# A MetaFormer block on one core: first dilation by halves, the third convolution by row groups

## The diff under test

The buffer of zero-padded third weights (`W3Z`) and what fills it go away; the third convolution multiplies the 32 rows of one image alone, for all four images in each half, image 3 into banks 4 and 5. Its channel sums come from two ACT passes with a running sum, those of images 0 to 2 from DVE as before; one chain then serves all four images, and image 3 is convolved again into banks 0 and 1 for its normalized output. The normalized outputs and residual sums of images 0 and 1 go by halves, both residuals on DVE; those of images 2 and 3 go to POOL. The first dilation runs by halves (rows 0 to 16, then 17 to 31, of its inputs), and the matmuls of the undilated branch stand behind the turned logits. Ten of the `keep_busy` matmuls go.

```diff
-        Y3_BANK = (0, 2, 6, 0)
+        Y3_BANK = (0, 2, 6, 4)
+        Y3_AGAIN = 0
 ...
+        ROWS_OF = ((0, RH + DILS[0]), (RH + DILS[0], HH))
 ...
@@ gpsimd
-            for t in (XD, XP[0], XP[1], WCB, W2B, W3Z):
+            for t in (XD, XP[0], XP[1], WCB, W2B):
 ...
-            s = slice(HW, 2 * HW)
-            pool.wait_ge(r3_done, 2)
-            nc.gpsimd.tensor_tensor(X[:, s], X[:, s], R3[:, 1, :], ALU.add).then_inc(x1_done[1], 1)
             for b in range(B // 2):
                 token_variance(b)
+                s = slice((b + 2) * HW, (b + 3) * HW)
+                pool.wait_ge(r3_done, 2 * (b + 3))
+                nc.gpsimd.tensor_tensor(X[:, s], X[:, s], R3[:, b + 2, :], ALU.add).then_inc(x1_done[b + 2], 2)
@@ scalar
             act.wait_ge(gaff_done, 1)
             act.wait_ge(zero_done, 3)
-            inner = (slice(PAD, PAD + HH), slice(PAD, PAD + WW))
-            nc.scalar.activation(XD[(slice(None),) + inner], plane(Z[:, :]), ACT.Relu,
-                                 bias=aff[:, 5:6], scale=aff[:, 4:5]).then_inc(xd_done, 1)
             r = HI[1]
-            nc.scalar.activation(XP[1][(r,) + inner], plane(Z[r, :]), ACT.Relu,
-                                 bias=aff[r, 7:8], scale=aff[r, 6:7]).then_inc(xh_done, 1)
+            for a, b in ROWS_OF:
+                inner = (slice(PAD + a, PAD + b), slice(PAD, PAD + WW))
+                nc.scalar.activation(XD[(slice(None),) + inner], plane(Z[:, :])[:, a:b, :], ACT.Relu,
+                                     bias=aff[:, 5:6], scale=aff[:, 4:5]).then_inc(xd_done, 1)
+                nc.scalar.activation(XP[1][(r,) + inner], plane(Z[r, :])[:, a:b, :], ACT.Relu,
+                                     bias=aff[r, 7:8], scale=aff[r, 6:7]).then_inc(xh_done, 1)
 
             def evacuate_logits(d):
-                act.wait_ge(logit_done, d + 1)
                 if d >= 2:
                     act.wait_ge(tlog_done, d - 1)
                 for h in range(2):
+                    if d == 0 and h == 0:
+                        act.wait_ge(upper_logit_done, 1)
+                    else:
+                        act.wait_ge(logit_done, d + 1)
                     nc.scalar.activation(LOG[:, d % 2, h * HALF:(h + 1) * HALF], PS[:, h, :],
                                          ACT.Copy, scale=1.0 / (SX * SW)).then_inc(log_done, 1)
 
             def exponential(d):
 ...
             def evacuate_filters(d):
-                act.wait_ge(ft_done, d + 1)
-                nc.scalar.activation(FT[0:8 * KK, d, :], PS[0:8 * KK, 5, :].bitcast(F16), ACT.Copy).then_inc(ftc_done, 1)
+                parts = [(ft_done, ftc_done, 5, slice(0, HW))]
+                if d == 0:
+                    parts = [(upper_ft_done, upper_ftc_done, 5, slice(0, HALF)),
+                             (ft_done, ftc_done, LOWER_FILTERS_BANK, slice(HALF, HW))]
+                for turned_, copied, b, s in parts:
+                    act.wait_ge(turned_, d + 1)
+                    nc.scalar.activation(FT[0:8 * KK, d, s], PS[0:8 * KK, b, :].bitcast(F16)[:, s], ACT.Copy).then_inc(copied, 1)
 ...
             act.wait_ge(gn2a_done, 1)
-            nc.scalar.activation(Y2[:, :], banks2(6), ACT.Relu, bias=aff[:, 5:6], scale=aff[:, 4:5]).then_inc(y2_done, 1)
-
-            def relu3(images):
-
-                part = slice(images[0], images[-1] + 1)
-                act.wait_ge(gn3v_done, images[-1] + 1)
-                inverse_std(mv3[:, 5, part], mv3[:, 4, part], gn3s_done)
-                act.wait_ge(gn3a_done, images[-1] + 1)
-                for b in images:
-                    nc.scalar.activation(R3[:, b, :], banks2(Y3_BANK[b]), ACT.Relu,
-                                         bias=mv3[:, 8, b:b + 1], scale=mv3[:, 7, b:b + 1]).then_inc(r3_done, 1)
+            for h in range(2):
+                nc.scalar.activation(Y2[:, h * HALF:(h + 1) * HALF], bank(6 + h), ACT.Relu,
+                                     bias=aff[:, 5:6], scale=aff[:, 4:5]).then_inc(y2_done, 1)
+
+            last = B - 1
+            act.wait_ge(y3_done, 2 * B)
+            nc.scalar.activation(R3[:, 2, :], banks2(Y3_BANK[last]), ACT.Copy, scale=1.0 / HW,
+                                 accum_out=mv3[:, 0, last:B]).then_inc(last_stats_done, 1)
+            nc.scalar.activation(R3[:, 3, :], banks2(Y3_BANK[last]), ACT.Square, scale=HW ** -0.5,
+                                 accum_out=mv3[:, 1, last:B]).then_inc(last_stats_done, 1)
+            act.wait_ge(gn3v_done, 1)
+            inverse_std(mv3[:, 5, :], mv3[:, 4, :], gn3s_done)
+            act.wait_ge(gn3a_done, 1)
+
+            def relu3(b, halves):
+
+                if b == B - 1:
+                    act.wait_ge(y3_done, 2 * B + 2)
+                n = HW // halves
+                y3 = banks2(Y3_AGAIN if b == B - 1 else Y3_BANK[b])
+                for h in range(halves):
+                    nc.scalar.activation(R3[:, b, h * n:(h + 1) * n], y3[:, h * n:(h + 1) * n], ACT.Relu,
+                                         bias=mv3[:, 8, b:b + 1], scale=mv3[:, 7, b:b + 1]).then_inc(r3_done, 2 // halves)
 
             def evacuate_tokens(b, groups=range(PT // 2)):
                 for g in (b * PT // 2 + i for i in groups):
 ...
-            relu3((0, 1, 2))
+            relu3(0, 2)
+            relu3(1, 2)
             evacuate_tokens(0)
             evacuate_tokens(1)
-            relu3((3,))
+            relu3(2, 1)
+            relu3(3, 1)
             for b in range(B // 2):
                 token_scale(b)
                 token_norm(b)
@@ vector
-            dve.wait_ge(zero_done, 6)
+            dve.wait_ge(zero_done, 5)
 ...
-                nc.vector.tensor_copy(W3Z[rows, b, :], prm_("w3")[rows, :]).then_inc(w3z_ready, 1)
 ...
-            dve.wait_ge(xd_done, 1)
-            inner = (slice(PAD, PAD + HH), slice(PAD, PAD + WW))
-            chain(nc.vector.tensor_scalar(XP[0][(HI[0],) + inner], XD[(HI[0],) + inner], SX, None, ALU.mult))
-            for i in range(2):
-                if i == 1:
-                    dve.wait_ge(xh_done, 1)
-                r = (HI[i],) + inner
-                nc.vector.scalar_tensor_tensor(XP[i][(LO[i],) + inner], XD[r], SX, XP[i][r], ALU.mult,
-                                               ALU.subtract).then_inc(xl_done, 1)
+            for n, (a, b) in enumerate(ROWS_OF):
+                dve.wait_ge(xd_done, n + 1)
+                inner = (slice(PAD + a, PAD + b), slice(PAD, PAD + WW))
+                chain(nc.vector.tensor_scalar(XP[0][(HI[0],) + inner], XD[(HI[0],) + inner], SX, None, ALU.mult))
+                for i in range(2):
+                    if i == 1:
+                        dve.wait_ge(xh_done, n + 1)
+                    r = (HI[i],) + inner
+                    nc.vector.scalar_tensor_tensor(XP[i][(LO[i],) + inner], XD[r], SX, XP[i][r], ALU.mult,
+                                                   ALU.subtract).then_inc(xl_done, 1)
 ...
-            dve.wait_ge(acc_done, 1 + len(ACCUMULATE))
             for h in range(2):
+                dve.wait_ge(acc_done, len(ACCUMULATE) + h)
                 chain(nc.vector.bn_stats(st[:, h, :], bank(6 + h)))
 ...
+            for h in range(2):
+                for b in range(B - 1):
+                    dve.wait_ge(y3_done, h * B + b + 1)
+                    last = nc.vector.bn_stats(st3[:, b, h, :], bank(Y3_BANK[b] + h))
+            chain(last)
+            for b in range(B - 1):
+                last = nc.vector.bn_aggr(mv3[:, 0:2, b], st3[:, b, :, :].rearrange("p a b -> p (a b)"))
+            chain(last)
+            m = mv3[:, :, 0:B - 1]
+            chain(nc.vector.tensor_tensor(m[:, 2, :], m[:, 0, :], m[:, 0, :], ALU.mult))
+            nc.vector.tensor_tensor(m[:, 1, :], m[:, 1, :], m[:, 2, :], ALU.add).then_inc(gs_done, 1)
+
+            m = mv3
+            means = bank(4, 2 * B).rearrange("p (v b) -> p v b", v=2)
+            dve.wait_ge(gm_done, 1)
+            chain(nc.vector.tensor_copy(m[:, 2:4, :], means))
+            chain(nc.vector.tensor_tensor(m[:, 4, :], m[:, 2, :], m[:, 2, :], ALU.mult))
+            nc.vector.scalar_tensor_tensor(m[:, 4, :], m[:, 3, :], GN_EPS, m[:, 4, :], ALU.add,
+                                           ALU.subtract).then_inc(gn3v_done, 1)
+            dve.wait_ge(gn3s_done, 1)
+            chain(nc.vector.tensor_scalar(m[:, 7, :], m[:, 5, :], gn[:, 4:5], None, ALU.mult))
+            chain(nc.vector.tensor_tensor(m[:, 8, :], m[:, 7, :], m[:, 2, :], ALU.mult))
+            nc.vector.tensor_scalar(m[:, 8, :], m[:, 8, :], -1.0, gn[:, 5:6], ALU.mult, ALU.add).then_inc(gn3a_done, 1)
+            for b in range(2):
                 for h in range(2):
+                    s = slice(b * HW + h * HALF, b * HW + (h + 1) * HALF)
+                    dve.wait_ge(r3_done, 2 * b + h + 1)
+                    nc.vector.tensor_tensor(X[:, s], X[:, s], R3[:, b, h * HALF:(h + 1) * HALF], ALU.add).then_inc(x1_done[b], 1)
-            for b in range(3):
-                channel_stats(b)
```

(91 more changed lines are left out.)

## The computation

```python
# x: (4, 128, 32, 32) float32
def dyn_branch(xd, w_cat, d):               # d = 1, 4, 8, 12
    f = softmax(conv2d(xd, w_cat, dil=d, pad=d), axis=1)      # 9 filters per pixel
    xp = pad(xd, d)
    return sum(xp[:, :, i*d:i*d+32, j*d:j*d+32] * f[:, 3*i+j : 3*i+j+1] for i in range(3) for j in range(3))

v  = layernorm_over_channels(x)
xd = relu(group_norm(conv1x1(v, w_scale1), gn1))              # 128 -> 32 channels
cat = concatenate([xd] + [dyn_branch(xd, w, d) for each d])   # 160 channels
y  = relu(group_norm(conv1x1(cat, w_scale2), gn2))            # 160 -> 32
y  = relu(group_norm(conv1x1(y, w_scale3), gn3))              # 32 -> 128, the third convolution
x  = x + y
t  = tokens(x)                                                # 4096 tokens of 128
t  = t + mixture_of_experts(layernorm(t), 8 experts, top 2, hidden 512, gelu)
```

## The kernel as it stood

| what | value |
|---|---|
| median of 3 runs | 353.59 us (352.47 to 354.57) |
| profiled execution | 353.37 us, span 351.6 us |
| mean granted clock of PE | 0.901 of full speed |
| PE, DVE, ACT, POOL busy | 83%, 52%, 41%, 58% |
| chain that ended last | PE 64%, DVE 16%, POOL 5%, ACT 5%, issue 4%, DMA 4% |

### Its profile

How to read it: one execution, slowest core, us unless ns; L and a number is a source line. 1 busy time by engine, 2 the same in 40 slices (tenths; PEclk the granted TensorE clock), 3 DMA queues, 4 the chain that set the end, 5 groups by cost and what they waited for, 6 DMA issues and landing times.

```text
span 351.6 us, 4649 instructions
## 1 busy us (share of the span) xinstructions
PE 290.7 (83%) x1454; PEld 203.2 (58%) x1454; DVE 181.2 (52%) x440; ACT 145.7 (41%) x344; POOL 203.3 (58%) x195
## 2 busy tenths in 40 slices
PE   2979899997998980845899999999999999994054
PEld 0225435253333450723798888888888888883033
DVE  3670599989994659987966001211111122222086
ACT  2641312121101075638765655445545534433082
POOL 9300076969690024046767777777777777764272
PEclk9998989697899996596999999999999999998555
DMA  7100000000000000656443565666666656630595
GB/s 295 60 1 2 0 2 0 0 2 0 0 0 0 3 1 1 239 181 205 139 144 122 172 184 173 216 181 184 216 179 179 219 177 179 207 131 24 188 358 193
DMA packets 13767, 41.79 MB, mean 119 GB/s; under 512 B 3120, under 2 KB 3120, under 8 KB 13744
## 3 DMA queue, kind: packets, MB, share of 16 engines
q1 hardware_dynamic: 8640, 29.52, 26.0%
q0 software_dynamic: 4096, 8.40, 7.8%
q10 hardware_dynamic: 1008, 3.59, 2.6%
HBM read 32.05 MB, written 9.44 MB: 118 GB/s over the span
## 4 chain that ended last, share of the span: by engine, by line
PE 64%; DVE 16%; POOL 5%; ACT 5%; issue 4%; DMA 4%; DVEq 0%; POOLq 0%; SPq 0%; ACTq 0%
PE PS L1350 20%; PE PS L1361 19%; PE PS L1224 5%; DVE PRF L818 5%; PE PS L1176 4%; PE PS L1210 3%; POOL RX L446 2%; DVE PRF L1129 2%; PE PS L1271 2%; PE PS L1339 2%; PE PS L1317 2%; DMA RX<-first_token_rows,dsti 2%; PE PS L1372 2%; PE PS L1290 2%; ACT SCR L621 2%
## 5 line engine op out<-in xcount | busy, mean ns | idle before, releaser
L653 ACT ACTIVATE MV<-PS,WE 128x256 f32<-128x256 f32 x156 | 61.1, 474 | 57.3 <-PE PS L1350 57.3
L501 POOL DMA_INDIRECT expert_rows<-RX,dsti x64 | 62.5, 976 | 25.1 <-issue 16.9
L1350 PE MATMUL PS<-SCR,WE 128*128 (+1 forms) x312 | 75.3, 385 | 0.1
L453 POOL TENSOR_TENSOR PRF<-PRF 128x1024 f32<-128x1024 f32 x21 | 49.5, 2361 | 44.0 <-DVE PRF L818 42.2
L1361 PE MATMUL PS<-MV,WE 128*128 128x256 f32 x312 | 73.7, 379 | 0.0
L1361 PEld LDWEIGHTS PS<-MV,WE 128*128 128x128 f32 x312 | 58.9, 190 | 7.9
L1350 PEld LDWEIGHTS PS<-SCR,WE 128*128 128x128 f32 x312 | 57.2, 193 | 7.2 <-issue 0.6
L1089 DVE TENSOR_SCALAR PRF<-PS,WE 128x256 f32 x30 | 14.5, 484 | 80.4 <-PE PS L1361 80.4
L494 POOL DMA_INDIRECT RX<-token_rows,dsti x46 | 44.1, 958 | 14.0 <-issue 14.0
L818 DVE TENSOR_TENSOR PRF<-RX,PS 128x512 f32<-128x512 f32 x66 | 41.7, 675 | 5.1 <-PE PS L1210 5.0
L494 POOL DMA_INDIRECT RX<-first_token_rows,dsti x18 | 19.9, 1103 | 20.8 <-DVE dsti L968 12.0
(11 more groups left out here) (231 smaller groups left out, 376.9 us busy)
## 6 DMA issues: line engine op xcount, KB each, us to landing
WE<-experts SPq DMA_DIRECT2D x39, 514.5 KB, 3.6
token_rows<-SCR SPq DMA_DIRECT2D x4, 512.0 KB, 3.3
SCR<-expert_rows SPq DMA_DIRECT2D x4, 512.0 KB, 8.0
SCR<-expert_rows ACTq DMA_DIRECT2D x4, 512.0 KB, 8.3
out<-PRF SPq DMA_DIRECT2D x8, 256.0 KB, 2.1
X<-x ACTq DMA_DIRECT2D x2, 512.0 KB, 6.5
X<-x SPq DMA_DIRECT2D x2, 512.0 KB, 8.3
first_token_rows<-SCR SPq DMA_DIRECT2D x2, 512.0 KB, 2.6
```

The lines of the kernel that those rows point to most:

```text
L453: nc.gpsimd.tensor_tensor(SUM2[:, d % 2, :], SUM2[:, d % 2, :], product_buffer(n), ALU.add).then_inc(ring_used, 1)
L501: nc.gpsimd.indirect_dma_start(yr, bass.IndirectOffsetOnAxis(ap=dsti[:, 1, q:q + 1].bitcast(U32), axis=0), YS[:, q % NR, :], None).then_in ...
L653: last = nc.scalar.activation(GF[:, j % 2, c * STEP:(c + 1) * STEP], first_layer(j, c), ACT.Gelu, bias=part(j, "b1")[:, c:c + 1])
L1350: last = nc.tensor.matmul(first_layer(j, c), part(j, "w1")[:, c * P:(c + 1) * P], columns, start=True, stop=True)
```

## Timing with the edit

Faster: a run takes 2.3% less time than it did.

| | before | changed |
|---|---|---|
| median | 353.52 us (352.15 to 354.57, 10 runs) | 345.28 us (342.54 to 347.62, 10 runs) |
| profiled execution | 353.37 us, span 351.6 | 342.36 us, span 340.6 |
| mean granted clock of it | 0.901 | 0.912 |

The ratio is 0.9767 with a 95% interval from 0.9723 to 0.9811: the changed kernel is faster, by 1.9 to 2.8%. The forecast was 342.5 us, with a range of 338.5 to 347.5. The profiled execution of the changed kernel is among its shortest, that of the kernel before lies at its median, so the two traces differ by 11.0 us and the medians by 8.2.

The account below looks back on a forecast made before the run. PE's expert layers set the end, their start bounded by a serial chain through convolutions, norms and routing; 5.3 us from the opening and first dilation plus 6 us from the third-convolution part is 11 us, so 342.5 us, range 338.5 to 347.5.

Parts of the forecast that it names:

- The opening: Before the first norm: four copies into W3Z of 0.21 us and a memset leave DVE's path, about 1.2 us less.
- The first dilation would reach the softmax: Turned logits reach the softmax, begun at 35.53, about 6 us earlier; about 0.8 us comes back; kept about 5.3 us.
- the filters' turns: First dilation: PE meets undilated matmuls and six taps of the next dilation before turning filters; about 0.8 us comes back.
- The filters' halves: First dilation's filters by halves: they add little, since PE runs three more taps before the spreads.
- The third convolution would take about 2 us: Third convolution: its 5.39 us become about 2 if the four row groups run at the same time.
- The group sums: Third convolution and second norm: the group sums are ready some 2.8 us earlier.
- The token statistics of images 0 and 1: After the second norm: token statistics, begun at 132.37, can end about 8 us earlier.
- about 6 would be left at the one-hot matmuls: Before the one-hot matmuls: the copies of 0.95 us come about 6 us earlier by the third-convolution part.
- slow fillers: Before the group means: PE stands still and runs its fillers slower; some of the about 8 us comes back.
- The sum of 11 us: Whole kernel: 5.3 us from the first dilation part plus 6 us from the third-convolution part, giving 342.5 us.
- The strongest way to slower: Row groups run one after another, PE's clock falls, POOL's residual delays first rows and gathers: 356 us; slower 0.02.

## Afterwards

### Why the prediction was right, and which of its steps were not

The forecast was 342.5 us in a range of 338.5 to 347.5, faster by over 0.5% with a chance of 0.94; measured were 345.28 us, against 353.52 before. The direction and the range held; the middle was 2.8 us too low.

**The main cause.** Two stretches of one serial chain became shorter, the first dilation and the stage from the second norm to the first gather of token rows, and the expert layers behind them started earlier. The execution of the changed kernel that took 345.26 us stands for the median; its span is 8.1 us shorter than that of the kernel before. 5.1 us of this are the opening and the first dilation (first spread of filters at 36.35 instead of 41.44 us). 3.1 us are the stage from the second norm to the gather (40.87 instead of 43.98 us), and 0.55 us come behind the gather. The product loops between first spread and second norm gave 0.65 us back (68.38 instead of 67.73). In the shortest execution, 342.36 us with a span 11.0 us shorter, the loops took 66.71 us, 1.0 less than before, as the second norm's statistics now start at 103.07, before PE's sums end at 103.89, and the stage took 39.99 us. The gain of the stage needs the row groups, that is, matmuls over the 32 rows of one image that PE can run side by side: with zero-padded weights over all 128 rows and the rest of the change in place, that stage took 44.21 us, and the kernel 349.38 instead of 346.25 us. Counted from the end of PE's sums before the second norm, the padded kernel reached the gather 0.6 us sooner than the kernel before (43.39 and 44.01 us), which is all that the rest of the change brought there by itself. The row groups without the rest of the change were not run, so they are shown to be necessary and not to be enough. The first dilation's part stands by itself: with it alone in the kernel before, the time was 350.02 against 353.78 us, and the later stage took 44.25 us, no less than before.

**The opening would give 1.2 us, as copies and a memset for the padded weights leave it.** It gave 1.0 (the variance of the first norm started at 14.21 instead of 15.21).

**The first dilation would reach the softmax about 6 us earlier, keep about 5.3.** The softmax came 5.6 us earlier and the first spread 5.1. The parts were right too: the taps lost their slow start (4.27 us for 35 matmuls, 5.49 before), the 1.98 us of undilated matmuls left the way, and the taps of the second dilation then held the filters' turns for about 0.6 us (34.37, their last values ready at 33.81). The filters' halves brought nothing to see: the first spread came right behind three taps, as forecast. With this dilation alone in the kernel before, the first gather came 3.99 us earlier.

**The third convolution would take about 2 us if the row groups run at the same time.** 2.00 us for eight matmuls; over 128 rows the same eight took 7.10, a factor of 3.55. The Trainium skill, "TensorE: Matmul & The Clock Gate", section "Measured speedup vs the span model", states 3.07 for four row groups of 32 with 512 columns; this trace agrees in kind and has the larger factor, and the measured one decides here. The group sums were forecast 2.8 us earlier by this part: the means came 8.28 us earlier, less 5.08 of the first dilation, 3.2.

**The token statistics of images 0 and 1 would end about 8 us earlier by the new third convolution and norm.** They ended at 122.37 instead of 135.55, which is 13.2, less the 5.1 of the first dilation 8.1.

**Of those 8, about 6 would be left at the one-hot matmuls just before the gather. This step failed in its mechanism, and its term was too large: 5.0 us in the shortest execution and 2.5 in the one at the median.** At the first gather 10.09 us were gained in the former and 7.55 in the latter, of which 5.1 came before the first spread. The forecast let 2 us go to ACT's queue, to POOL's residual ahead of image 1's variance and to slow fillers. What it did not have is that DVE stood for 3.7 us, held twice while POOL ran the residual sums of images 2 and 3: 2.00 us for a 0.29 us instruction and 2.20 for a 0.17 us one, both ending within 0.2 us of POOL's. With the residuals cut to 8 columns both were short again. An instruction that reduces (0.28 us at 125.49) ran unhindered beside the first of these POOL sums. The forecast counted POOL's sums only as a delay of POOL's own later work, and not as something that can stop DVE. The Trainium skill, "SBUF — State Buffer", section "Who interferes with whom", says that a DVE sum with two SBUF inputs, or a copy, cast or scalar form in its two-port modes, is blocked for the whole GpSimd instruction where that one was issued first, and that a reduction on this chip is not: the trace agrees with both halves. But the hold was not the only limit: without it the gather came only 1.3 us earlier (38.66 instead of 39.99 us after the second norm), as ACT's normalization of image 1, the tokens that PE turned behind it at a clock of 0.50 and ACT's copies behind those ended next. From the masks to the gather it still took 14.87 us without the holds (14.50 with them, 13.07 in the kernel before), and no run takes this part further apart.

**The sum took every duration as fixed; this is the larger part of the 2.8 us by which the middle was too low.** The sum of 11 us is what the profiled executions of the two kernels show (353.37 and 342.36 us), but the latter was the shortest of 22, so that the sum matched it is in part luck. An execution of the changed kernel near its median took 345.26 us, and 2.6 of the 2.9 us above the shortest lie in two places: the product loops took 68.38 instead of 66.71 us when PE's clock was 0.84 instead of 1.00 in the fourth dilation, and the masks came 0.9 us later when the fillers after the group means ran in 5.28 instead of 4.44 us. The forecast named slower fillers but no clock in the product loops. The traces of the changed kernel and of its variants agree on the loops: 66.7 to 66.8 us in the three with 0.99 or 1.00 between 84 and 95 us, 68.0 to 68.4 in the four with 0.80 to 0.84, and 69.9 in one with 0.66. The kernel before spreads as well (351.5 to 356.3 us in 39 executions), but its clock was never below 0.897; of 22 executions of the changed kernel, 8 took 346.7 us or more, at 0.879 to 0.889 (and one 344.93 us at 0.883). Taking fillers away before the first dilation, so that PE stood 1.48 us, did not stop them (345.43 us, with one at 348.58). Two kernels spread less: the early dilation alone in the kernel before (350.02 us) and the changed kernel with zero-padded third weights (349.38 us) stayed within 1.6 and 1.0 us and above 0.900, 12 executions in all. One might look for the reason in the stretch of 3.65 us in which PE stands before the group means of the changed kernel, and which these two do not have. But the product loops come before that stretch, the padded kernel's traced execution had slow loops as well (68.36 us at 0.84), and with 27 instead of 30 fillers ahead of the first dilation, and the same 3.65 us, none of 6 executions fell below 0.894. Why the clock falls more often stays open. These counts are small, and no execution at 0.88 of the changed kernel itself was traced.

**The strongest way to slower** had the row groups in turn, a lower clock and late first rows, and 356 us. Forced to run in turn by waits, the groups took 15.56 us at a mean clock of 0.55 and the kernel 355.43 us; without these waits they ran together in 2.00 us, so it did not come to that.

### What to carry to other kernels

Before four small contractions on different rows are padded to the full height, give each its own row group: here that was worth 5.1 us of matmul time and, together with the reordering around it, 3.1 to 4.0 us of its stage, while the reordering without it was worth at most 0.6 us. When work is moved to POOL because it is off the path, look at which DVE instructions run beside it: a 2.4 us sum there held an instruction of 0.2 us to its own end. And a forecast from one trace needs a term for PE's granted clock, by stage, where PE sets the pace in some executions.

### What the runs showed that was not expected

- The first three dilations hardly felt PE's clock (in every trace but one the fourth's filters were made 47.4 to 47.7 us after the first spread, with the clock at 0.86 to 0.93 between 36.4 and 84 us; 48.4 in the run with the row groups in turn, at 0.83), the fourth did: from there to DVE's last sum, the same work took 16.4 us with the clock at 1.00 between 84 and 95 us, 17.4 with 0.80, 18.0 with 0.84, and 18.5 with 0.66.
- A pause did not decide the clock by its length alone. After 1.48 us and 0.27 us more PE ran on at the full clock; in the kernel before, after 1.86 and 0.77 us with one matmul between, it ran slow for 2.6 us. After the same 3.65 us before the group means, the twelve fillers took 4.44 us in one execution of the changed kernel, 5.28 in another and 2.75 in a third.
- A wait between matmuls that could overlap was dear: eight that take 2.00 us together and 7.10 in a stream took 15.56 us with a wait between each two. The clock was 0.55 there and 1.00 in the other two, so not all of it is the waits.
